# Value products of two steps side by side in the planned order of a causal attention, with five slots of exponentials

**Profile.** The page is one execution under the profiler, slowest core; times in us unless marked ns, Lnnn a source line. Parts: engine busy times, 40 slices in busy tenths (PEclk is TensorE's granted clock), DMA queues, the critical chain, the costliest instruction groups (busy, mean ns, idle before and its releaser), DMA issues. The chain is left out here.

```text
span 506.8 us, 8036 instructions; the slowest of 8 cores (503.1 to 506.8 us)
## 1 busy us (share of the span) xinstructions
PE 426.1 (84%) x2619; PEld 205.3 (41%) x2619; DVE 353.9 (70%) x964; ACT 306.2 (60%) x556; POOL 186.1 (37%) x218
## 2 busy tenths in 40 slices
PE   1866999899997799999999999656558878956996
PEld 0322433233333254444444444233314444534884
DVE  5499899898977567697657556556778777026674
ACT  2675886398986665755555555346326775844664
POOL 9005366032621236455555555434101011201564
PEclk9976899799999999999999999959576999985998
DMA  6335331203100081000000000000200000000000
GB/s 125 98 85 115 89 80 33 62 18 78 49 1 1 1 202 54 3 0 1 0 2 1 0 1 0 1 1 0 42 0 1 2 1 1 2 0 2 1 2 12
DMA packets 11594, 14.80 MB, mean 29 GB/s; under 512 B 2432, under 2 KB 10112, under 8 KB 11232
## 3 DMA queue, kind: packets, MB, share of 16 engines
q1 hardware_dynamic: 11552, 14.29, 11.7%
HBM read 12.53 MB, written 0.13 MB: 25 GB/s over the span
## 5 line engine op out<-in xcount | busy, mean ns | idle before, releaser
L2169 POOL TENSOR_TENSOR hl_moe<-hidden_moe,hh_moe 128x512 f16<-128x512 f32 (+1 forms) x99 | 98.9, 999 | 93.9 <-ACT hh_moe L1967 92.9
L1967 ACT ACTIVATE hh_moe<-hidden_moe 128x512 f16<-128x512 f32 (+1 forms) x99 | 55.5, 560 | 78.8 <-DVE hidden_moe L2117 76.9
L2117 DVE TENSOR_TENSOR hidden_moe<-ps,gated_moe 128x512 f32<-128x512 f32 (+1 forms) x96 | 57.9, 603 | 53.9 <-DVE gated_moe L2109 42.7
L1161 ACT ACTIVATE prob_attention<-ps 128x512 f32<-128x512 f32 x144 | 75.2, 606 | 23.6 <-PE ps L1109 23.3
L1084 PE MATMUL ps<-k_stack,q_stack 128*128 128x512 f16 (+1 forms) x192 | 56.1, 364 | 8.6 <-DVE half_max_attention L1254 4.5
L1254 DVE CUSTOM_DVE_ANT_0 junk_attention<-ps,w_causal 128x512 bf16<-128x512 f32 (+3 forms) x128 | 54.9, 484 | 5.1 <-PE ps L1084 4.8
L2109 DVE SCALAR_TENSOR_TENSOR gated_moe<-ps,act_g_moe 128x512 f32<-128x512 f32 (+1 forms) x96 | 57.0, 594 | 1.6 <-ACT act_g_moe L1989 1.1
L1989 ACT ACTIVATE act_g_moe<-ps 128x512 f32<-128x512 f32 (+1 forms) x99 | 50.5, 511 | 3.7 <-PE ps L1664 3.7
L1109 PE MATMUL ps<-q_stack,k_stack 128*128 128x512 f16 (+2 forms) x192 | 50.8, 342 | 1.3 <-ACT prob_attention L1161 1.0
L1662 PE MATMUL ps<-x_halves,wh 128*128 128x512 f16 x132 | 50.0, 379 | 0.0
L1663 PE MATMUL ps<-x_halves,wl 128*128 128x512 f16 x132 | 50.0, 379 | 0.0
(11 more groups left out here) (250 smaller groups left out, 719.1 us busy)
## 6 DMA issues: line engine op xcount, KB each, us to landing
raw_weights_attention<-in_experts SPq DMA_DIRECT2D x33, 192.0 KB, 2.7
w_pick<-in_pick SPq DMA_DIRECT2D x1, 1024.0 KB, 15.7
q_stack<-q_flat SPq DMA_DIRECT2D x16, 64.0 KB, 2.0
w_k_decay<-in_k_decay SPq DMA_DIRECT2D x1, 960.0 KB, 12.2
w_b_wu<-in_b_wu SPq DMA_DIRECT2D x1, 864.0 KB, 8.7
x_tok<-in_x SPq DMA_DIRECT2D x2, 256.0 KB, 4.1
q_stack<-max_neg_attention SPq DMA_DIRECT2D x32, 1.0 KB
w_b_wq<-in_b_wq SPq DMA_DIRECT2D x1, 512.0 KB, 6.6
```

The source lines that it names most:

```text
L1161: nc.scalar.activation(prob[:, n % PROBS, i, 0:width], bank(S_BANKS + t % ST_BANKS)[:, 0:width], ACT.Exp, scale=scale).then_inc(exp_done, 1)
L1967: nc.scalar.activation(hh[:, u % RING, :], hidden[:, u % RING, :], ACT.Copy).then_inc(high_done, 1)
L2117: nc.vector.tensor_tensor(hidden[:, u % RING, :], turn_bank("P", u)[:, 0:width], gated[:, u % RING, :], ALU.mult)\
L2169: nc.gpsimd.tensor_tensor(hl[:, u % RING, :], hidden[:, u % RING, :], hh[:, u % RING, :], ALU.subtract)\
```

**Timings so far.**

| what | value |
|---|---|
| time, median of 3 runs | 509.33 us (508.86 to 509.39) |
| span of the profiled execution, slowest core | 506.8 us (all cores 503.1 to 506.8) |
| TensorE (PE) busy | 426.1 us, 84% |
| VectorE (DVE) busy | 353.9 us, 70% |
| ScalarE (ACT) busy | 306.2 us, 60% |
| GpSimd (POOL) busy | 186.1 us, 37% |
| value products of the first attention, first to last start | 54.2 to 174.0 us |
| instructions of the value products | 384 matmuls, median 551 ns each, four strips at a time |

**Task.**

```python
q = (x @ Wq + bq).reshape(B, T, H, D)              # B=2, T=1024, H=16, D=8
...
attn = jnp.einsum('bqhd,bkhd->bhqk', q, k) * scale
causal = jnp.tril(jnp.ones((T, T), dtype=bool))
attn = jnp.where(causal, attn, -jnp.inf)
attn = jax.nn.softmax(attn, axis=-1)
out = jnp.einsum('bhqk,bkhd->bqhd', attn, v).reshape(B, T, C)
return out @ Wo + bo
```

**Modification.** The planner offers the value products of two neighbouring steps of a block as one choice, which may start when both slots are whole, and puts both into the list next to each other; one step alone is offered when it is the last of its block or when all slots are taken. Its model of time counts 0.12 us (SWITCH) for going into a run of value products and 0.12 us for coming out of it. The exponentials get five slots, not four, and the transposed normed tile shares its buffer with the transposed attention tile. No instruction is added or taken away; the list has the same items.

```diff
@@ -735,6 +735,9 @@
 
 
 HOP = 0.2
+
+
+SWITCH = 0.12
 
 
 def mixed_order(todo, steps, s_banks, st_banks, probs, first_units, transfer, lead, chain, after, ahead):
@@ -786,14 +789,24 @@
         v = len(values)
         if v < n and steps[v][0] - 2 < turned_back:
             b = steps[v][0]
-            start = max(pe, whole[v] + HOP, sums[b - 2] + HOP if b - 2 in sums else 0.0)
-            choices.append((start, (probs - (n - v)) * sum(a for _, a in steps[v][1]), ("PV", v, 0, 0)))
+            alone = v + 1 == len(steps) or steps[v + 1][0] != b
+            both = not alone and v + 1 < n
+            if alone or both or n - v >= probs:
+                start = max(pe, whole[v + both] + HOP, sums[b - 2] + HOP if b - 2 in sums else 0.0)
+                choices.append((start, (probs - (n - v)) * sum(a for _, a in steps[v][1]), ("PV", v, int(both), 0)))
         if turned_back in sums:
             choices.append((max(pe, bank_free() + HOP, sums[turned_back] + HOP), 0.4, ("ON", turned_back, 0, 0)))
         if not choices:
             return order
         first = min(start for start, _, _ in choices)
         start, _, item = min((c for c in choices if c[0] <= first + 0.1), key=lambda c: c[1])
+        if item[0] == "PV" and item[2]:
+            order.append(("PV", item[1], 0, 0))
+            item = ("PV", item[1] + 1, 0, 0)
+            pe = start = start + SWITCH + steps[item[1] - 1][2]
+            values.append(pe)
+        elif item[0] == "PV":
+            start += SWITCH
         order.append(item)
         kind, a = item[0], item[1]
         if chain_at is not None and stage < len(chain) and item == chain[stage][1]:
@@ -845,6 +858,7 @@
         else:
             pe = start + steps[a][2]
             values.append(pe)
+            pe += SWITCH
             b = steps[a][0]
             if a + 1 == len(steps) or steps[a + 1][0] != b:
                 act = max(act, pe + HOP) + 0.6
@@ -910,7 +924,7 @@
     MR = HG * HALF
     scale = D ** -0.5 / QS ** 2
     S_BANKS, ST_BANKS, O_BANK = 3, 3, 6
-    PROBS = 4
+    PROBS = 5
     JUNK = S_BANKS + ST_BANKS
 
     prob = ph.sb("prob", [P, PROBS, HG, BANK], F32)
@@ -928,7 +942,7 @@
     mv = ph.sb("mv", [P, HALF, 2], F32)
     ve = ph.sb("ve", [P, 4, HALF], F32)
     xn = ph.sb("xn", [P, HALF, C], F32)
-    xnT = ph.sb("xnT", [P, BANK], F32)
+    xnT = attnT
     score = ph.sb("score", [P, HALF, E], F32)
     routing = Routing(nc, ph, w, HALF)
     (biased, stat_ready, var_ready, rstd_ready, shift_ready, xn_ready, xnT_ready, high_ready, power_ready) = ph.sem(
```

**Estimate beforehand.** TensorE was taken to bound the first attention from about 99 to 151 us, ScalarE its last block. 2 to 3 us removed before the last maxima, against 2 to 2.5 given back, left about 0.7 off: 508.6 us, range 505.2 to 512.0.

**Outcome.** Slower: a run takes 0.92% more time than it did.

The changed kernel takes 514.06 us (median of 4 runs, 512.93 to 514.19) against 509.1 us on the same chip: ratio 1.0092, 95% interval 1.0076 to 1.0108. The profiled execution has a span of 511.2 us on its slowest core. On the chips of the later runs most cores had a lower granted clock behind the first attention, so whole times are compared there by the median span of the cores with a mean granted clock above 0.9, medians in us take all runs, and ratios leave out those in which the cores of one die were slowed.

A forecast was written before the change was run, and what follows sets the result against it.

The forecast's parts named there:

- A pair saves TensorE 0.2 to 0.27 us: First attention, TensorE: two steps' value products run together were estimated to save 0.2 to 0.27 us per pair.
- Nine pairs in the middle, where TensorE sets the pace, therefore take 2 us off: Three seven-step blocks of the first attention bound by TensorE: three pairs each, nine in all, about 2 us off.
- strongest way to be slower: Middle blocks: pairs starve ScalarE, with 0.6 us in 10 to spare; kernel near 512 us; chance of slower overall 0.36.
- The fifth slot moves one step's products past the last maxima, 1 us: End of the TensorE-bound stretch: one more step's products, 1.0 us, slip into TensorE's wait after the last maxima at 151.33.
- The last block gives back 2 to 2.5 us, 0.6 to 1.0 per pair: Last block, ScalarE sets the pace: it idles 0.6 to 1.0 us per pair, up to three times, 2 to 2.5 us lost.
- The first half brings little, under 0.5 us off: First half of the first attention: its four pairs save an estimated under 0.5 us, as VectorE is nearly full.
- Pairs that fall into a conversion cost nothing: Pairs during weight conversions, when ScalarE needs no scores, would cost nothing, and the time would go to 506 us.

**Why the prediction was wrong.**

The forecast was 508.6 us, nearly no change; measured were 514.06.

The main cause of the measured outcome is the pairs. Two steps' value products side by side keep TensorE from score products for 2.17 us (0.31 in, 1.86 through), 0.86 longer than one step and longer than three banks of scores, about 0.6 us each, feed the engines behind them. ScalarE then idles 1.19 us behind a pair against 0.33 behind a single step, VectorE 1.23 to 1.56 against 0.57, and neither has room to make it up. What shows it: in a list planned without pairs, with everything else of the change in place, the first attention took 128.0 to 130.6 us on the eight cores; with nothing but the value products moved together in that list it took 135.3 to 136.4, as much as the changed kernel (134.9 to 136.4), against 130.5 to 132.1 before.

In the changed kernel's own list standing together is not all of it. With up to four score products put back between the steps of its pairs the first attention took 134.6 to 136.9 us, no less, though that list goes in and out of value products about as often (36 times) as the list without pairs (38). What is left there is the order that the planner made around its pairs: VectorE still idles 0.8 to 1.1 us at six places in the middle, where the kernel before left it 0.6 at most. And one piece of that order can be seen: VectorE does the statistics of a layer norm directly ahead of the last two maxima, and TensorE waits 1.8 us for those maxima; in the kernel before it didn't wait there.

Point by point:

- *A pair saves TensorE 0.2 to 0.27 us.* Right: 0.23 us, 0.09 on the way in and 0.14 on the way out. The Trainium skill (TensorEngine Tiling (Array Packing), "Key Properties") says that changing the tiling mode drains TensorE; this trace agrees in so far as value products in 32-column strips start 0.31 us after a full-array product, and full-array products follow each other in 0.22.
- *Nine pairs in the middle, where TensorE sets the pace, therefore take 2 us off.* This is the step that failed: the saving was there, but it did not shorten the stage. With the pairs put together in blocks 4 to 6 of the old list alone, TensorE went into value products nine times fewer, 2.1 us saved, and the stage got 1.2 us longer on cores at the same granted clock: TensorE's waiting grew by about 3.2 us. TensorE was busy 9.96 of 10 us there before, but ScalarE 9.38 and VectorE 8.98: three engines nearly full, each feeding or freeing the others' banks. In the changed kernel TensorE idled 3.17 us between the maxima of blocks 5 and 7, before 0.49; 1.81 of that is the wait for the last maxima. The prediction had this as its strongest way to be slower, "nine pairs would cost more than the 2 us saved", with a time near 512 us; it was the case, and it named ScalarE only, where VectorE starved as much.
- *The fifth slot moves one step's products past the last maxima, 1 us.* The products did move in the changed kernel (96 matmuls behind the last maxima, 88 before), but not by the slot: five slots alone changed nothing (ratio 0.9995, 0.9977 to 1.0012). The gain of about that size appears only in the list planned with the costs of a run and without pairs: the stretch from the maxima of block 5 to those of block 6 is 1.05 us shorter with one step's value products fewer in it, and that kernel took 0.9952 of the time before (0.9927 to 0.9978). The pairs more than took it back.
- *The last block gives back 2 to 2.5 us, 0.6 to 1.0 per pair.* The mechanism was right, the size not. The idle per pair is 0.86 us more than for a single step, but the pairs put together there cost 1.1 us in the old list. In the changed kernel the stretch behind the last maxima is even 0.26 us shorter than before: its scores go on 4.37 us behind these maxima, before 5.98, and then, with the same 26 banks left, need 20.77 us to the mixture, before 19.42. With the pairs opened these 20.77 became 19.94.
- *The first half brings little, under 0.5 us off.* Wrong in sign: from the first maxima to those of block 4 the changed kernel needs 1.5 us more (45.3 against 43.85 on the fastest cores), and the old list with its pairs together 1.35 us more than with them apart. VectorE is the fullest engine up to the fourth maxima (22.29 of 23.61 us busy before, on core 6) and starves behind a pair.
- *Pairs that fall into a conversion cost nothing.* Borne out for ScalarE alone: a pair from 126.31 to 128.17 us under a conversion left no idle of it, the one ahead of it, uncovered, 1.30 us. VectorE has no such cover and idled 1.20 us behind the covered pair.

What stays open: how the changed kernel's loss divides between its pairs standing together and the order planned around them. Moving value products together cost 3.6 us in the old list and 7.7 us in the list without pairs, by the shortest stretches, but taking the pairs of the finished list apart gained nothing. Part of that order is the wait of 1.8 us for the last maxima; what the other differences are worth, such as 30 banks of key-major scores between the maxima of blocks 5 and 6 where the old list has 26, wasn't measured. Nor was it tried whether the costs of a run help with four slots alone.

**What to carry to other kernels.**

Before grouping work on a busy engine to save its switching cost, compare the length of the group with what its buffers hold for the engines behind it: here 2.17 us of products against three banks of about 0.6 us each, so a saving of 0.23 us was bought with about 0.9 us of idle on ScalarE and 0.7 to 1.0 us on VectorE. Where three engines are each nearly full in one stretch (here 9.96, 9.38 and 8.98 of 10 us), the fullest is not the only bound; read what the change does to the next two. A saving on the fullest of them was real here, 2.1 us, and came back as 3.2 us of its own waiting. And test a change of several parts by its parts: here the part that could have stayed, 0.5% faster, was hidden under the one that cost more.

**What the runs showed of the hardware.**

A run of value products in strips takes as long for eight matmuls of 512 columns as for sixteen of 384 and 128, the same columns in all (both 1.00 us from its start to the next product's), so a change of the weights inside a run costs nothing that shows, and only the ways in and out do.

Not expected was how exactly the stage repeats: at a granted clock of 1.00 the stretches from the maxima of block 5 to those of block 6 came out within 0.02 us of each other on all cores of a kernel, while whole times moved by several per cent with the granted clock behind the stage. Such a stretch settled differences that the whole times could not.

Nor was it expected that TensorE's clock would fall on some cores behind a longer wait. TensorE's timeline of the changed kernel behind the last maxima, on core 5 and then on core 6:

```profile
154.56 0.27 PE L1104 MATMUL ps<-w_ident,row_max_attention 128*16 128x128 f32 x1 [1.81 <-DVE row_max_attention L1279]
154.76 3.98 PE L1140 MATMUL ps<-prob_attention,v_group 128*32 128x512 f32 x32
```

```profile
154.97 0.27 PE L1104 MATMUL ps<-w_ident,row_max_attention 128*16 128x128 f32 x1 [1.82 <-DVE row_max_attention L1279]
155.17 2.36 PE L1140 MATMUL ps<-prob_attention,v_group 128*32 128x512 f32 x32
```

After the same wait of 1.8 us the same value products take 3.98 us on core 5 and 2.36 on core 6. On core 5 the granted clock is 0.50, the lower of the two levels (1.2 GHz), from 156.0 to 158.7 us, and 1.00 (2.4 GHz) again from 160; on core 6 it is 1.00 throughout. The stretch is 1.06 us longer on core 5 (26.20 against 25.14). With the pairs opened, and the same wait, four of the eight cores took 25.3 to 25.4 us for it at a mean granted clock of 0.93 or 0.94, the other four 24.3 at 1.00. In the six kernels without this wait the granted clock of the stretch was 1.00 on all cores, also where TensorE waited 1.61 or 1.72 us a little later, in the two lists without pairs. So such a wait can cost a core another microsecond, on some cores and not on others; that it is the wait that lets the clock fall is not shown.
